# A recommendation tower on one core: the half tile's copies issued by ScalarE, the MLP's first layer in split parts, and a new order of the MLP's tiles

**Profile.** One profiled execution on the slowest core, in us unless ns is written; L12 is line 12 of the kernel. 1 busy time (PEld: TensorE's weight loads), 2 busy tenths in 40 slices (PEclk: granted clock), 3 DMA queues, 4 the chain that ended last, 5 costly groups with the idle time before them and its releaser, 6 DMA issues.

```text
span 1130.0 us, 11441 instructions
## 1 busy us (share of the span) xinstructions
PE 1090.4 (96%) x3562; PEld 661.7 (59%) x3562; DVE 1028.7 (91%) x574; ACT 593.3 (53%) x509; POOL 741.8 (66%) x333
## 2 busy tenths in 40 slices
PE   3689999999999999999999999999999999999998
PEld 1255655666565566656665666556565656656664
DVE  1489999999999999999999999999999999999973
ACT  0155555556655555565455456555555565555534
POOL 6456767776777777768777777777777778742110
PEclk9889999999999999999999999999999999999999
DMA  6665545665544566554545665544565554444200
GB/s 209 189 165 140 149 143 141 176 169 148 144 155 129 140 176 176 155 151 132 144 134 166 175 159 155 139 142 134 153 176 175 149 149 142 142 125 145 77 0 1
DMA packets 73575, 162.96 MB, mean 144 GB/s; under 512 B 14785, under 2 KB 39874, under 8 KB 73554
## 3 DMA queue, kind: packets, MB, share of 16 engines
q1 hardware_dynamic: 62658, 155.70, 48.4%
q0 software_dynamic: 8192, 4.21, 2.5%
q10 hardware_dynamic: 2704, 2.78, 0.8%
HBM read 95.52 MB, written 8.39 MB: 92 GB/s over the span
## 4 chain that ended last, share of the span: by engine, by line
PE 89%; DVE 5%; DMA 3%; issue 1%; SPq 1%; POOL 1%; ACT 0%; ACTq 0%; DVEq 0%; POOLq 0%
PE z_ps L667 86%; PE u_ps L667 2%; DVE raw L564 2%; DVE prod_lo L570 1%; DVE prod L508 1%; DMA twice<-raw 1%; PE mlp_ps L667 1%; DMA x_roll<-x_dram 1%; POOL gathered L345 0%; DMA x_dram<-gathered 0%; DMA base_sb<-in_row_base 0%; SPq L406 0%; DMA gathered<-in_table,rows_sb 0%; DVE top_a L585 0%; ACT h_roll L886 0%
## 5 line engine op out<-in xcount | busy, mean ns | idle before, releaser
L667 PE MATMUL z_ps<-prod,w_sb 128*128 128x512 f32 x1280 | 570.8, 592 | 4.3 <-DVE prod L508 2.1
L345 POOL DMA_INDIRECT gathered<-in_table,rows_sb x256 | 452.4, 1767 | 73.9 <-issue 68.0
L667 PEld LDWEIGHTS z_ps<-prod,w_sb 128*128 128x128 f32 x1280 | 242.1, 189 | 263.4 <-issue 249.1
L917 ACT CAST prod_hi<-raw 128x2048 fp32r<-128x2048 f32 x160 | 305.2, 1907 | 166.1 <-DVE raw L564 165.4
L564 DVE TENSOR_TENSOR raw<-h_roll,x_roll 128x2048 f32<-128x2048 f32 x160 | 363.2, 2287 | 2.2 <-DMA h_roll<-h_roll 1.0
L508 DVE TENSOR_TENSOR prod<-mlp_ps,x_roll 128x2048 f32<-128x2048 f32 x124 | 280.5, 2286 | 16.9 <-DMA x_roll<-x_dram 11.2
L667 PE MATMUL z_ps<-prod_hi,w_hi 128*128 128x512 f32 x648 | 249.4, 465 | 2.3 <-DVE prod_lo L570 2.3
L356 POOL TENSOR_TENSOR prod_lo<-raw,prod_hi 128x2048 fp32r<-128x2048 f32 x32 | 146.8, 4588 | 139.7 <-DVE prod_lo L570 113.0
L570 DVE TENSOR_TENSOR prod_lo<-raw,prod_hi 128x2048 fp32r<-128x2048 f32 x98 | 223.9, 2287 | 1.0
L365 POOL TENSOR_TENSOR prod_lo<-raw,prod_hi 128x2048 fp32r<-128x2048 f32 x30 | 138.9, 4630 | 122.2 <-DVE prod_lo L570 122.2
L667 PE MATMUL z_ps<-prod_lo,w_hi 128*128 128x512 f32 x648 | 205.2, 397 | 0.0
(11 more groups left out here) (62 smaller groups left out, 329.8 us busy)
## 6 DMA issues: line engine op xcount, KB each, us to landing
x_roll<-x_dram SPq DMA_DIRECT2D x128, 512.0 KB, 5.3
x_base<-x_dram SPq DMA_DIRECT2D x32, 512.0 KB
h_roll<-h_roll SPq DMA_DIRECT2D x32, 448.0 KB, 4.8
h_roll<-h_roll SPq DMA_DIRECT2D x32, 384.0 KB, 5.6
h_roll<-h_roll SPq DMA_DIRECT2D x32, 320.0 KB, 6.2
x_dram<-gathered SPq DMA_DIRECT2D x64, 128.0 KB, 1.7
twice<-raw SPq DMA_DIRECT2D x124, 64.0 KB
h_roll<-h_roll SPq DMA_DIRECT2D x32, 192.0 KB, 7.4
```

Of the source, the lines that this page charges most:

```text
L345: nc.gpsimd.indirect_dma_start(gathered[:, u, g * DIM:(g + 1) * DIM], None, table, bass.IndirectOffsetOnAxis(ap=rows_sb[:, col:col + 1], a ...
L667: return nc.tensor.matmul(*args, **kw)
L917: nc.scalar.copy(prod_hi[:, SPLIT_SLOT[r], :, :], raw[:, RAW_SLOT[r], :, :]).then_inc(hi_ready, 1)
```

**Starting point.**

| what | value |
|---|---|
| median of 3 runs | 1131.53 us (1128.57 to 1132.23) |
| profiled execution | 1131.81 us, span 1130.0 us |
| TensorE (PE) busy over the span | 1090.4 us (96%) |
| VectorE (DVE) busy | 1028.7 us (91%) |
| ScalarE (ACT) busy | 593.3 us (53%) |
| PE busy, 0 to 62 us | 1.69 + 13.69 + 15.79 us |
| PE busy, 500 to 1075 us | 574.64 of 575.00 us |
| PE busy, 1098 to 1113 us | 15.00 of 15.00 us |
| VectorE's first whole product of chunk 0 starts, its raw16 starts | 24.15 us, 31.99 us |
| ScalarE's cast of the half tile (hi_lo), one | 0.62 us |
| granted PE clock, 40 to 62 us and 62 to 90 us | 0.84 and 0.88 of full speed |
| granted PE clock from 90 us on | 1.00 |

**Computes.**

```python
e = jnp.stack([tbl_f[ids[:, f]] for f in range(32)], axis=1)       # (1024, 32, 32)
# interaction layers, W0 (128, 32*32), W1 (128, 64*32), W2 (1, 64*32):
z = jnp.einsum('bhd,bmd,ohm->bod', h, x, W.reshape(O, H, F))
z = relu(z + b)                # h = z[:, :64], direct = z[:, 64:], except in the last layer
# all direct parts are summed over d: 64 + 64 + 1 = 129 columns
h = jnp.concatenate([z, dense_ctx], axis=1)                       # (1024, 145)
h = jnp.maximum(h @ W_top1 + b_top1, 0.0)                         # 512
h = jnp.maximum(h @ W_top2 + b_top2, 0.0)                         # 256
y = h @ W_top3
```

**Change tried.** The four copies of the half tile are now issued by ScalarE in every chunk, between its copy of h and its first rounding, and no longer by SyncE. In chunk 0 SyncE loads `x_part16` first, and VectorE makes `raw16` before the other products. The MLP's first layer works in split parts: its 128-row part in three fp32r matmuls, and its 17 other rows (padded to 32), which stand three times in one operand (rounded, rounded, rest) against their weights (rounded, rest, rounded), in one. ScalarE rounds these operands and VectorE makes their rests. The first tile of the second layer (tile 8) now runs before the second half's first-layer tiles are closed. Cut to its core:

```diff
+MLP_ORDER = (0, 1, 2, 3, 8, 4, 5, 6, 7, 9, 10, 11)
...
+def mlp_count(n):
+
+    return MLP_ORDER.index(n) + 1
...
+        top_a_hi, top_a_lo = [prod_hi[:, SPLIT_SLOT[A1], k, :] for k in range(2)]
+        top_b_parts = prod_lo[:, SPLIT_SLOT[A1], 0, :]
+        wt1a_hi, wt1a_lo = [prod_lo[:, SPLIT_SLOT[A1], 1, k * TOP1:(k + 1) * TOP1] for k in range(2)]
+        wt1b_parts = hi_lo16
...
-        def double16(eng):
-
-            rows = P // 2
-            for copy in range(2):
-                for t in range(2):
-                    eng.dma_start(twice16[copy * rows:(copy + 1) * rows, t * PART:(t + 1) * PART],
-                                  raw16[t:P:2, :]).then_inc(twice16_ready, 16)
...
+        def half_cols(part, j):
+
+            return part[:, j * BANK:(j + 1) * BANK]
+
+        def as_half(part, j):
+
+            return half_cols(part, j).rearrange("p (a g) -> p a g", a=UNROLL * QUADS)
...
+            def load_part16(c, s):
+
+                at = c * (2 * FIELDS * CHUNK)
+                sp.dma_start(x_part16[:, s, :], bass.AP(x_dram.tensor, at + FIELDS // 2 * CHUNK,
+                                                        [[CHUNK, FIELDS], [PART, QUADS], [1, PART]])
+                             ).then_inc(x_part16_loaded[s], 16)
...
+                if is_first(c):
+                    load_part16(c, s)
                 if not isinstance(c, int) or c != 1:
                     load_base(c)
-                if reuses:
-                    sp.wait_ge(raw16_ready, made16)
-                    sp.wait_ge(lo16_ready, before)
-                    double16(sp)
...
-                        sp.dma_start(x_part16[:, s, :], bass.AP(x_dram.tensor, at + FIELDS // 2 * CHUNK,
-                                                                [[CHUNK, FIELDS], [PART, QUADS], [1, PART]])
-                                     ).then_inc(x_part16_loaded[s], 16)
+                        if not is_first(c):
+                            load_part16(c, s)
...
-            sp.wait_ge(raw16_ready, CHUNKS)
-            sp.wait_ge(lo16_ready, CHUNKS - 1)
-            double16(sp)
...
+            def product16(c, u, group):
+                s = u % 2
+
+                dve.wait_ge(gather_done[u], (group + 1) * (16 * GATHERS))
+                dve.wait_ge(x_part16_loaded[s], (c - s + 2) * 8)
+                wait(dve, twice16_ready, c * 64)
+                nc.vector.tensor_tensor(raw16[:, :], gathered[:, u, :], x_part16[:, s, :], ALU.mult
+                                        ).then_inc(raw16_ready, 1)
...
+                if is_first(c):
+                    product16(c, u, group)
...
-                dve.wait_ge(gather_done[u], (group + 1) * (16 * GATHERS))
-                dve.wait_ge(x_part16_loaded[s], (c - s + 2) * 8)
-                wait(dve, twice16_ready, c * 64)
-                nc.vector.tensor_tensor(raw16[:, :], gathered[:, u, :], x_part16[:, s, :], ALU.mult
-                                        ).then_inc(raw16_ready, 1)
+                if not is_first(c):
+                    product16(c, u, group)
...
-            layer2(CHUNKS - 1, UNROLL - 1, CHUNKS // UNROLL - 1)
-            sum_direct(CHUNKS - 1, UNROLL - 1, CHUNKS // UNROLL - 1)
-            sum_z2(CHUNKS // UNROLL - 1)
-
-            dve.wait_ge(mlp_loaded, 16 * 7)
-            dve.wait_ge(split_used, CHUNKS * SPLIT1)
-            nc.vector.tensor_copy(wt2_hi, wt2_sb).then_inc(wt2_hi_ready, 1)
-            dve.wait_ge(wt2_hi_ready, 1)
-            nc.vector.tensor_tensor(wt2_lo, wt2_sb, wt2_hi, ALU.subtract).then_inc(wt2_ready, 1)
-            for n in range(BATCH_HALVES * M1):
+            dve.wait_ge(wt1a_hi_ready, 1)
+            nc.vector.tensor_tensor(wt1a_lo, wt1a_sb[:, :], wt1a_hi, ALU.subtract).then_inc(wt1a_ready, 1)
+            dve.wait_ge(wt1b_hi_ready, 1)
+            nc.vector.tensor_tensor(wt1b_parts[FIELDS:2 * FIELDS, :], wt1b_sb[FIELDS:2 * FIELDS, :],
+                                    wt1b_parts[FIELDS:2 * FIELDS, :], ALU.subtract).then_inc(wt1b_ready, 1)
+
+            def top_a_rest(j):
+
+                dve.wait_ge(top_a_hi_ready, j + 1)
+                nc.vector.tensor_tensor(as_half(top_a_lo, j), half_batch(top_a[:, :], j), as_half(top_a_hi, j),
+                                        ALU.subtract).then_inc(top_a_ready, 1)
+
+            def top_b_rest(j):
+
+                dve.wait_ge(top_b_hi_ready, j + 1)
+                nc.vector.tensor_tensor(as_half(top_b_parts[2 * FIELDS:3 * FIELDS, :], j),
+                                        half_batch(top_b[0:FIELDS, :], j),
+                                        as_half(top_b_parts[0:FIELDS, :], j), ALU.subtract).then_inc(top_b_ready, 1)
+
+            def mlp1_rest(n):
+
                 j, m = divmod(n, M1)
                 cols = slice(j * BANK, (j + 1) * BANK)
                 dve.wait_ge(mlp1_rounded, n + 1)
                 nc.vector.tensor_tensor(mlp1_lo[:, m, cols], mlp1[:, m, cols], mlp1_hi[:, m, cols], ALU.subtract
                                         ).then_inc(mlp1_split, 1)
+
+            top_a_rest(0)
+            top_b_rest(0)
+            layer2(CHUNKS - 1, UNROLL - 1, CHUNKS // UNROLL - 1)
+            sum_direct(CHUNKS - 1, UNROLL - 1, CHUNKS // UNROLL - 1)
+
+            dve.wait_ge(mlp_loaded, 16 * 7)
+            dve.wait_ge(split_used, CHUNKS * SPLIT1)
+            nc.vector.tensor_copy(wt2_hi, wt2_sb).then_inc(wt2_hi_ready, 1)
+            top_a_rest(1)
+            dve.wait_ge(wt2_hi_ready, 1)
+            nc.vector.tensor_tensor(wt2_lo, wt2_sb, wt2_hi, ALU.subtract).then_inc(wt2_ready, 1)
+            sum_z2(CHUNKS // UNROLL - 1)
+            for n in range(M1):
+                mlp1_rest(n)
+            top_b_rest(1)
+            for n in range(M1, 2 * M1):
+                mlp1_rest(n)
...
             def top1_a(n):
                 j, m = divmod(n, M1)
-                mm(free_bank(n), wt1a_sb[:, m * P:(m + 1) * P], half_batch(top_a[:, :], j),
-                   start=True, stop=False)
+                to = free_bank(n)
+                outs = slice(m * P, (m + 1) * P)
+                mm(to, wt1a_hi[:, outs], half_cols(top_a_hi, j), start=True, stop=False)
+                mm(to, wt1a_hi[:, outs], half_cols(top_a_lo, j), start=False, stop=False)
+                mm(to, wt1a_lo[:, outs], half_cols(top_a_hi, j), start=False, stop=False)
 
             def top1_b(n):
                 j, m = divmod(n, M1)
-                mm(mlp_banks[n % banks], wt1b_sb[:, m * P:(m + 1) * P], half_batch(top_b[:, :], j),
+                mm(mlp_banks[n % banks], wt1b_parts[:, m * P:(m + 1) * P], half_cols(top_b_parts, j),
                    start=False, stop=True).then_inc(mlp_done, 1)
+
+            def top2(n):
+                j, m = divmod(n - BATCH_HALVES * M1, M2)
+                cols = slice(j * BANK, (j + 1) * BANK)
+                to = free_bank(n)
+                outs = slice(m * P, (m + 1) * P)
+                for k in range(M1):
+
+                    pe.wait_ge(mlp1_split, j * M1 + k + 1)
+                    mm(to, wt2_hi[:, k, outs], mlp1_hi[:, k, cols], start=k == 0, stop=False)
+                    mm(to, wt2_hi[:, k, outs], mlp1_lo[:, k, cols], start=False, stop=False)
+                    last = mm(to, wt2_lo[:, k, outs], mlp1_hi[:, k, cols], start=False, stop=k == M1 - 1)
+                last.then_inc(mlp_done, 1)
...
-            pe.wait_ge(direct_summed, CHUNKS // BATCH_HALVES)
-            pe.wait_ge(z2_row[0], 16 * UNROLL)
+            pe.wait_ge(wt1a_ready, 1)
+            pe.wait_ge(wt1b_ready, 1)
+            pe.wait_ge(top_a_ready, 1)
+            pe.wait_ge(top_b_again_ready, 1)
+            pe.wait_ge(top_b_ready, 1)
             for n in range(M1):
                 if n == 1:
                     layer2_u(CHUNKS - 1, UNROLL - 1)
@@ -823,27 +899,20 @@
                 top1_b(n)
 
             pe.wait_ge(h2_ready, 2 * CHUNKS)
-            pe.wait_ge(direct_summed, CHUNKS)
+            pe.wait_ge(direct1_ready, CHUNKS)
+            pe.wait_ge(top_a_ready, 2)
             for n in range(M1, 2 * M1):
                 top1_a(n)
-            pe.wait_ge(z2_row[1], 16 * UNROLL)
-            for n in range(M1, 2 * M1):
-                top1_b(n)
             n = BATCH_HALVES * M1
             pe.wait_ge(wt2_ready, 1)
-            for j in range(BATCH_HALVES):
-                cols = slice(j * BANK, (j + 1) * BANK)
-                for m in range(M2):
-                    to = free_bank(n)
-                    outs = slice(m * P, (m + 1) * P)
-                    for k in range(M1):
-
-                        pe.wait_ge(mlp1_split, j * M1 + k + 1)
-                        mm(to, wt2_hi[:, k, outs], mlp1_hi[:, k, cols], start=k == 0, stop=False)
-                        mm(to, wt2_hi[:, k, outs], mlp1_lo[:, k, cols], start=False, stop=False)
-                        last = mm(to, wt2_lo[:, k, outs], mlp1_hi[:, k, cols], start=False, stop=k == M1 - 1)
-                    last.then_inc(mlp_done, 1)
-                    n += 1
```

(96 more changed lines are left out.)

**Effect.** About level: a run takes 0.38% less time than it did.

| | before | after |
|---|---|---|
| median, 20 runs each | 1131.80 us | 1127.98 us |
| lowest to highest | 1128.57 to 1134.14 us | 1120.74 to 1131.62 us |
| profiled execution, span | 1131.81 us, 1130.0 us | 1127.21 us, 1125.4 us |

The ratio is 0.9962 with a 95% interval of 0.9949 to 0.9975: faster by 0.38%, or 4.3 us of 1131.8 (the two medians lie 3.8 us apart), where 10 us were forecast. The times of after spread twice as wide as those of before (10.9 and 5.6 us), and four of its 20 runs took 1120.7 to 1122.8 us, about what was forecast. In the later timings one run of before (1890.24 us, granted clock 0.56) and one of after (1146.67 us, 0.95) were in a slow state, and no ratio counts them.

A forecast was written before the change was run, and what follows sets the result against it. TensorE was taken to bound the kernel, busy for 574.64 of 575.00 us from 500 to 1075 us. The sum was 1131.5 - 7.5 (start) - 2.5 (end) = 1121.5 us, range 1113 to 1127.5 us.

The forecast's parts named there:

- the start: TensorE's two half-tile waits, 7.61 us in chunk 0 and 3.63 us in chunk 1, shrink; 7.5 of 11.2 us counted.
- the end: MLP's first layer in split matmuls saves at least 4.4 us of TensorE's time; part comes back, 2.5 us counted.
- the loop: ScalarE takes on 2.59 us of issues per chunk but waits for TensorE anyway; no change in time expected.
- the 8 us that were estimated: At the start, raw16 done by about 24 us instead of from 31.99 on, so the four copies go out earlier.
- the loads of chunk 1: Products of chunk 1 need their own loads of x, hardly earlier; so 7.5 us taken, not 11.2 us.
- The clock, left in the range: Granted clock of 0.84 and 0.88 between 40 and 90 us may rise with less idle time; no separate gain counted.
- The feared delay of 1.0 us a chunk: ScalarE's issues delay its first rounding; reaching TensorE in 31 chunks adds 31 us, about 1152 us; chance of slower 0.06.

**Why the prediction was wrong.**

**The outcome.** The kernel became faster by 0.38% (ratio 0.9962, 0.9949 to 0.9975): 1127.98 us, where 1121.5 us was forecast and a range of 1113 to 1127.5 us. The direction was right. Of the sum, 7.5 us at the start and 2.5 us at the end, the start failed and the end held.

**The step that failed: the two waits of TensorE at the start.** They were 7.61 and 3.63 us before, both for the half tile, and 7.5 of these 11.2 us were counted as gain. In the trace after, the loop runs only 2.0 us earlier, in a second trace of the same kernel 0.5 us; a single trace is uncertain by some 1.6 us, as one with the MLP changed alone and the start as before differs from before by that much. With the copies changed alone the kernel gained about 2.4 us (ratio 0.9979, 0.9959 to 1.0), and with the half tile's product back behind the others of chunk 0 it was not slower than after within the measurement (0.9976, 0.9963 to 0.9989). The copies went out 11.79 us earlier, more than the 8 us that were estimated, but the half tile's matmuls of chunk 0 came only 4.91 us earlier, since they stand behind the second pair of products in TensorE's order: its product started at 31.34 us against 29.78, and its matmuls took 5.40 us against 3.70.

**The main cause: TensorE's release of the half tile came late while GpSimd's gathers ran.** The chain from the half tile goes on over ScalarE's activation, which waits for that tile's last matmul only. Before, the tile came at 43.43 us, behind the last gather (41.95 + 0.95 = 42.90 us), and the activation started 0.04 us behind the matmul's recorded end. After, the matmul ended at 39.55 us by its record, among gathers that ran to 44 us, and the activation started 2.92 us later, at 42.47: of 4.91 us won, 2.19 were left. With chunk 2's gathers held until the tile was through, the activation started 0.04 us behind that end, at 36.85 us, and the kernel took 1124.2 us (ratio 0.9942, 0.9918 to 0.9965, which overlaps that of after); with chunk 1's loads of x held in their place it still started 2.20 us behind. SyncE, which waited for the same matmul there, went on at the same time (41.68 us, ScalarE at 41.62), so the delay was not ScalarE's own.

What the release was worth is shown best by two traces of one program, after with more unused matmuls in TensorE's waits: the half tile came 7.40 and 7.05 us earlier than before and the clock was full up to 58 us in both, but the activation started 0.04 and 4.77 us behind the recorded end, and the last chunk's half tile stood 6.61 and 3.28 us earlier. The late activation goes on by the rotated copies of h, for which VectorE waited 2.75 us in the second of them.

Over all traces the picture is: five of six with gathers running behind the matmul show a release 1.8 to 4.8 us late, one shows 0.04 us; all five without them, before among these, show 0.04 or 0.05 us. So the gathers are needed for the delay of this tile, but don't bring it every time. The spread of the times fits with that: 10.9 us over 20 runs of after, 1.5 us over four with the gathers held. How a gather holds the release back was not shown, and holding the gathers has other effects too: with chunk 1's loads held, holding the gathers as well brought the kernel from 1134.54 to 1130.95 us, although chunk 1's first product came no earlier (49.01 against 48.52 us). So the share of the release in the lost time is known only roughly.

The Trainium skill ("Perfetto Trace Analysis", the section on the Tensor Engine instruction) says that a matmul's end in a profile is estimated, and that the semaphore is raised only once PSUM, the memory that it writes to, has acknowledged all bytes. The traces agree that the recorded end is no proof of the release: the gap was 0.04 us in some and up to 4.77 us in others.

**The second part: the loads of chunk 1 set the next step, as the prediction said, but they cost more than it allowed.** With the gathers held and the release on time, TensorE waited 3.92 us for chunk 1's first product, which had waited 5.10 us for its base of x and started at 40.79 us against 45.59 before. With the gathers held, the half tile of chunk 2 came 4.38 us earlier than before (94.61 against 98.99 us; after 97.11), and that of the last chunk 5.36 us. The best trace of any kernel with this start, one with laid-in matmuls and the release on time, has 6.61 us there. So 7.5 us was too much even with the release on time, and with it late after's traces stood 2.0 and 0.5 us ahead.

**The clock, left in the range, was no gain.** Its halved stretch did not go away but moved: before it lay at 41 to 48 us and again at 62 to 68 us, after at 34.4 to 37.8 us and 44.7 to 51.5 us, behind waits of 3.18 and 3.98 us, and there it hit the layers' matmuls. The 24 matmuls of chunk 1 took 13.21 in place of 10.46 us:

```profile
34.00:38.00 4.00, 4.00 (x6) 0.57 0.91 279
38.00:44.00 6.00, 4.12 (x11) 1.00 0.79 289
44.00:52.00 8.00, 5.90 (x8) 0.57 0.75 194
```

(Windows of TensorE after: stretch, length, busy, granted clock, DMA share, GB/s.) The level there is 1.2 of 2.4 GHz. Matmuls laid into these waits kept the clock full up to 58 us in two traces and still gave no better time (1128.79 and 1127.90 us), so the clock is not the main cause. It is not free either: in the second trace of after eight matmuls behind a wait of 2.96 us took 5.37 in place of 3.67 us, at a granted clock of 0.59 from 94 to 98 us, and chunk 2's half tile came no earlier than before (99.01 against 98.99 us). The Trainium skill ("TensorE: Matmul & The Clock Gate", "HAM oscillation") tells that waits for data make the engine start its next work at the low clock; the trace agrees in that both halved stretches stand behind such waits, but not every wait did it: with laid-in matmuls one of 3.26 us, at 42.6 to 45.8 us, was followed by full clock.

**What held: the loop.** The forecast was no cost from ScalarE's 2.59 us of issues in each chunk, and the half tiles stand 2.0 us earlier from chunk 7 to the last without a change. The feared delay of 1.0 us a chunk, 1152 us in all, did not come: the issues overlap the copy before them, the first rounding comes 0.33 us later, and ScalarE still waits 0.63 us for TensorE behind it.

**What held: the end.** Forecast 2.5 us; the stretch from the MLP's first matmul to the end went from 32.04 to 29.44 us, 2.6 us less, and the MLP changed alone gave a ratio of 0.9983 (0.9971 to 0.9995), about 1.9 us, with 29.4 us for that stretch in its trace. As forecast, part of TensorE's saving came back as a wait, 1.80 us for the split parts.

**What to carry to other kernels.**

A wait that is taken away is worth only what the next step on the chain can use: read when that step's own inputs land, and what else runs on the chip at the new, earlier time. An earlier matmul is not yet an earlier consumer, so compare its recorded end with the start of the engine that waits for it, and if a gap stands there, move the other traffic (here GpSimd's gathers) and look again. And where runs of one kernel spread over 11 us, one trace says little: here a second trace of the same kernel parted the clock from the late release.

**What was not expected of the hardware.**

- With indirect gathers running, TensorE's release of a waiting ScalarE came 1.8 to 4.8 us behind the matmul's recorded end in five of six traces; without them 0.04 to 0.05 us in five of five. Two releases inside before's gathers, at 30.0 and 35.8 us, came at once by the trace's semaphore records; the first of these came 2.73 us late with the MLP changed alone, where the start is the same.
- Of TensorE's 406 releases in the trace after, 376 are recorded within 0.05 us of the matmul's recorded end, 117 of them while a gather of the loop ran. Three, all before 40 us, came 2.64, 2.90 and 6.15 us late, and 27 have no record. So the delay was seen in the start alone.
- A profile's releaser "remote", or "another core or an unknown queue", on a program of one core stood for just that gap (10.34 us on the chain, of which 2.9 us are the gap itself).
